# Message sorting in groups of 256 edges: 3 slots, 104 block rows, four sorts a step, and the hid product after the edge products

**Profile.** The page is one execution under the profiler, slowest core; times in us unless marked ns, Lnnn a source line. Parts: engine busy times, 40 slices in busy tenths (PEclk is TensorE's granted clock), DMA queues, the critical chain, the costliest instruction groups (busy, mean ns, idle before and its releaser), DMA issues. The chain is left out here.

```text
span 8641.8 us, 309506 instructions
## 1 busy us (share of the span) xinstructions
PE 6887.1 (80%) x97278; PEld 4345.3 (50%) x97278; DVE 8001.4 (93%) x25314; ACT 2084.1 (24%) x6204; POOL 1838.1 (21%) x2436
## 2 busy tenths in 40 slices
PE   1783888888888887888866888888888888888887
PEld 1212666666666664333325666666666666433332
DVE  7798999999999998999987999999999999999998
ACT  0001444444444442000002333333333333100000
POOL 0001333333333331000002333333333333200000
PEclk9999999999999999999988999999999999999999
DMA  4003222222222222222213333333333333211111
GB/s 160 2 1 132 72 72 72 72 72 72 72 72 72 72 72 75 74 76 76 74 58 91 89 88 89 88 89 88 89 88 89 89 89 89 64 44 42 43 43 41
DMA packets 517541, 637.83 MB, mean 74 GB/s; under 512 B 299502, under 2 KB 302925, under 8 KB 516330
## 3 DMA queue, kind: packets, MB, share of 16 engines
q1 hardware_dynamic: 452141, 492.47, 23.0%
q0 software_dynamic: 64480, 142.48, 5.0%
q10 hardware_dynamic: 720, 0.92, 0.0%
HBM read 465.02 MB, written 170.04 MB: 73 GB/s over the span
## 5 line engine op out<-in xcount | busy, mean ns | idle before, releaser
L1057 POOL DMA_INDIRECT mail<-arena,dest_idx x1612 | 1659.1, 1029 | 3671.1 <-ACT arena L1175 3602.9
L1360 PE MATMUL sort_ps<-parts,arena 128*128 128x100 bf16 x32240 | 1724.0, 207 | 858.5 <-DVE arena L1637 855.0
L1678 DVE TENSOR_SCALAR arena<-ramp,number 128x500 bf16<-128x500 f16 x7500 | 2028.3, 345 | 142.1 <-PE weight_ps L1390 46.5
L1390 PE MATMUL weight_ps<-arena 128*85 128x500 bf16 (+1 forms) x7500 | 1851.3, 379 | 377.5 <-DVE arena L1678 337.7
L1360 PEld LDWEIGHTS sort_ps<-parts,arena 128*128 128x128 bf16 x32240 | 1536.3, 96 | 1008.1 <-issue 1007.7
L1637 DVE TENSOR_SCALAR arena<-ramp,pos 128x640 bf16<-128x640 f16 x6448 | 2043.1, 379 | 0.0
L1609 DVE TENSOR_TENSOR arena<-weight_ps,factor 128x240 f32<-128x240 f32 (+1 forms) x3224 | 1373.8, 441 | 184.6 <-PE weight_ps L1348 170.0
L1390 PEld LDWEIGHTS weight_ps<-arena 128*85 128x85 bf16 (+1 forms) x7500 | 731.2, 112 | 1475.9 <-issue 1026.2
L1348 PE MATMUL weight_ps<-arena,hidden 64*128 64x120 f32 (+1 forms) x12896 | 1453.9, 323 | 1.3 <-issue 1.3
L1348 PEld LDWEIGHTS weight_ps<-arena,hidden 64*128 64x128 f32 x12896 | 937.6, 186 | 742.1 <-issue 657.0
L1617 DVE TENSOR_REDUCE parts<-arena 128x80 f32<-128x480 f32 (+1 forms) x1612 | 1180.1, 732 | 27.8
(11 more groups left out here) (216 smaller groups left out, 3756.5 us busy)
## 6 DMA issues: line engine op xcount, KB each, us to landing
attr<-in_attr SPq DMA_DIRECT2D x1612, 96.0 KB
place_row<-place_rows SPq DMA_DIRECT2D x403, 256.0 KB, 3.3
arena<-mail SPq DMA_DIRECT2D x150, 550.0 KB, 3.6
arena<-mail SPq DMA_DIRECT2D x150, 312.5 KB, 2.9
mail<-arena,dest_idx POOLq DMA_INDIRECT x1612, 2.9
window<-node SPq DMA_DIRECT2D x403, 33.0 KB, 1.8
slot_row<-slot_rows SPq DMA_DIRECT2D x806, 12.0 KB, 2.5
mail<-zero SPq DMA_DIRECT2D x25, 440.0 KB
```

Source lines behind the costliest of these rows:

```text
L1057: nc.gpsimd.indirect_dma_start(mail[:, :], bass.IndirectOffsetOnAxis(dest_idx[:, 2 * s.odd + c:2 * s.odd + c + 1], 0), box[:, 2 * s.odd + ...
L1360: mm = nc.tensor.matmul(sort_ps[:, k * SORTED:(k + 1) * SORTED], one_hot[:, c, t, k * P:(k + 1) * P], upper[:, s.odd, c * PAIRS + t, M0:M0 ...
L1390: mm = nc.tensor.matmul(tally_ps[0:PARTS, odd, 0:IN_BUCKET], mail_in[:, k % 3, i * BATCH + j, 0:PARTS], spread_hot[:, m % 2, j, :], start= ...
L1678: ins = nc.vector.tensor_scalar(spread_hot[:, m % 2, j, :], ramp[:, 0:IN_BUCKET], number[:, k % 2, i * BATCH + j:i * BATCH + j + 1], None, ...
```

**Starting point.**

- median of 3 runs: 8646.84 us
- the profiled execution: time, span: 8643.6 us, 8641.8 us
- VectorE (DVE) busy: 8001.4 us (93%)
- TensorE (PE) busy: 6887.1 us (80%)
- ScalarE (ACT) busy: 2084.1 us (24%)
- GpSimd (POOL) busy: 1838.1 us (21%)
- 700 to 3600 us (most of layer 1): DVE, PE busy: 2684.55, 2364.01 of 2900 us
- 3600 to 4700 us (mostly the tally of layer 1): 962.47, 847.07 of 1100 us
- 4700 to 8000 us (most of layer 2): 3203.40, 2786.91 of 3300 us
- sort matmuls (PE L1360): 32240, 1724.0 us busy

**Task.**

```python
w = relu(edge_attr @ w1 + b1) @ w2 + b2              # per edge, NS*NS + NS*NV = 320 weights
x = node_attr[dst]                                   # NS = 16, NV = 4
msg_s = einsum('ei,eij->ej', x, wa) / sqrt(NS)
msg_v = einsum('ei,eij,ec->ejc', x, wb, sh1) / sqrt(NS)
out = seg_mean(concat([msg_s, msg_v]), src, N)       # then batch norm: s0, v0
# layer 2: new weights, s = s0[dst], v = v0[dst]
msg = (einsum('ei,eij->ej', s, wa) + einsum('eic,ec,eij->ej', v, sh1, wb) / sqrt(3)) / sqrt(NS + NV)
result = x + batch_norm(seg_mean(msg, src, N))
```

**Modification.** Every step has four sorts of 256 edges in place of two of 512. A row of mail holds 3 messages in place of 5, and a sort sends 104 rows in place of 128. The one-hot rows have 3 x 104 = 312 columns in place of 640; a sort is 6 matmuls with 128 moving columns, in place of 20 with 100. On TensorE the sorts are spread between the edge products, and the hid product of the next step comes after the fourth edge product. The tally reads 7 chunks of 21 messages a partition and bucket in place of 6 of 25, through two buffers in place of three. The tables of the preparation have 1612 groups in place of 806.

```diff
-SLOTS = 5
+SLOTS = 3
+BLOCKS = 104
+SORT_TILES = 2
+SORTS = TILES // SORT_TILES
-CHUNKS, CH_GROUPS = 13, 62
+CHUNKS, CH_GROUPS = 13, 124
+HALVES, HALF_GROUPS = 2 * CHUNKS, CH_GROUPS // 2
-PIECES = ((0, 16), (16, 32), (32, 47), (47, 62))
+PIECES = tuple((lo, min(lo + 18, CH_GROUPS)) for lo in range(0, CH_GROUPS, 18))
-ROOM, LEAST = 3840, 3328
+ROOM, LEAST = 6272, 5760
-SORTED = 100
-PER_CHUNK, CHUNKS_IN = 5, 6
-BATCH = 5
+SORTED = 128
+PER_CHUNK, CHUNKS_IN = 7, 7
+BATCH = 7
...
-                for c in range(CHUNKS):
+                for c in range(HALVES):
                     dve.wait_ge(tiles_in[c % 2], 32 * (c // 2 + 1))
                     nc.vector.scalar_tensor_tensor(out=moved_tile[c % 2], in0=start_tile[c % 2], scalar=part,
...
-        one_hot = carve(0, 2 * PAIRS * SLOTS * P, BF16)...
-        mail_in = carve(2560, 3 * PER_CHUNK * SLOTS * RC, BF16)...
+        one_hot = carve(0, TILES * SLOTS * BLOCKS, BF16)...
+        mail_in = carve(3500, 2 * PER_CHUNK * SLOTS * RC, BF16)...
...
# open_mail (sync engine)
-                        after(sp, tallied, (b * CHUNKS_IN + k - 2) * BATCHES)
+                        after(sp, tallied, (b * CHUNKS_IN + k - 1) * BATCHES)
...
# fill_box (ScalarE)
-                        nc.scalar.copy(dest_idx[:, 2 * s.odd + c:2 * s.odd + c + 1], dest[:, bass.ds(s.n * 2 + c, 1)])
-                        nc.scalar.copy(box[:, 2 * s.odd + c, :].rearrange("p (k r) -> p k r", r=RC),
-                                       sort_ps[:, 0:SLOTS * SORTED]...
+                        if c == 0:
+                            for k in range(SORTS):
+                                after(act, mailed[SORTS * s.odd + k], 16 * s.half)
+                            nc.scalar.copy(dest_idx[:, s.odd, :], dest[:, bass.ds(s.n * SORTS, SORTS)])
+                        after(act, sorted_done, SORTS * s.n + c + 1)
+                        nc.scalar.copy(
+                            box[0:BLOCKS, SORTS * s.odd + c, :].rearrange("p (k r) -> p k r", r=RC),
+                            sort_ps[0:BLOCKS, 0:SLOTS * SORTED]...
...
# sort_messages (TensorE)
                         for k in range(SLOTS):
-                            for t in range(PAIRS):
-                                mm = nc.tensor.matmul(sort_ps[:, k * SORTED:(k + 1) * SORTED],
-                                                      one_hot[:, c, t, k * P:(k + 1) * P],
-                                                      upper[:, s.odd, c * PAIRS + t, M0:M0 + SORTED],
+                            for t in range(SORT_TILES):
+                                mm = nc.tensor.matmul(sort_ps[0:BLOCKS, k * SORTED:(k + 1) * SORTED],
+                                                      one_hot[:, c, t, k * BLOCKS:(k + 1) * BLOCKS],
+                                                      upper[:, s.odd, c * SORT_TILES + t, M0:M0 + SORTED],
...
# the step of TensorE; early, late = range(SORTS // 2), range(SORTS // 2, SORTS)
                     def body(s):
-                        edge_product(s, 0)
-                        edge_product(s, 1)
-                        if s.has_prev and s.prev().has_prev:
-                            sort_messages(s.prev().prev(), 1)
+                        for j, c in enumerate(late):
+                            edge_product(s, j)
+                            if s.has_prev and s.prev().has_prev:
+                                sort_messages(s.prev().prev(), c)
                         if s.has_next:
                             key_product(s.next())
                         edge_product(s, 2)
+                        edge_product(s, 3)
+                        if s.has_prev:
+                            sort_messages(s.prev(), 0)
                         if s.has_next:
                             hidden_product(s.next())
-                        edge_product(s, 3)
                         if s.later(2):
                             pick_slots(s.later(2))
                         if s.has_prev:
-                            sort_messages(s.prev(), 0)
+                            sort_messages(s.prev(), 1)
...
# positions (VectorE)
-                        for t in range(PAIRS):
-                            ins = nc.vector.tensor_scalar(one_hot[:, c, t, :], ramp[:],
-                                                          s.cols(pos, c * PAIRS + t, 1), None, ALU.is_equal)
+                        for t in range(SORT_TILES):
+                            ins = nc.vector.tensor_scalar(one_hot[:, c, t, :], ramp[:, 0:SLOTS * BLOCKS],
+                                                          s.cols(pos, c * SORT_TILES + t, 1), None, ALU.is_equal)
```

More of the change, by code:

```diff
@@ L98 @@
 RC1, RC2 = 3 * F1 + 4, 3 * F2 + 2
-SORTED = 100
-PER_CHUNK, CHUNKS_IN = 5, 6
-BATCH = 5
+SORTED = 128
+SPANS = tuple((lo, min(lo + SPLIT, GROUPS)) for lo in range(0, GROUPS, SPLIT))
+PER_CHUNK, CHUNKS_IN = 7, 7
+BATCH = 7
 BATCHES = PER_CHUNK * SLOTS // BATCH
@@ L107 @@
 ARENA = 10700
-MAIL_ROWS = BUCKETS * ROOM + 4 * P
+MAIL_ROWS = BUCKETS * ROOM + 2 * SORTS * P
 assert BUCKETS * BUCKET_COLS == NODE_COLS and CHUNKS * CH_GROUPS == GROUPS and ROOM == P * PER_CHUNK * CHUNKS_IN
-assert BATCHES * CHUNKS_IN % 2 == 0 and CHUNKS_IN % 3 == 0 and BUCKETS % 2 == 1
+assert BATCHES * CHUNKS_IN % 2 == 1 and CHUNKS_IN % 2 == 1 and BUCKETS % 2 == 1
 def after(eng, sem, value):
@@ L337, in order_edges @@
         picked_rank = [room_c[:, k * 512:k * 512 + 500] for k in range(2)]
-        start_tile = [v[:, 0:CH_GROUPS * (BUCKETS + 1)] for v in (room_a, room_b)]
-        step_tile = [v[:, CH_GROUPS * (BUCKETS + 1):2 * CH_GROUPS * (BUCKETS + 1)] for v in (room_a, room_b)]
+        start_tile = [v[:, 0:HALF_GROUPS * (BUCKETS + 1)] for v in (room_a, room_b)]
+        step_tile = [v[:, HALF_GROUPS * (BUCKETS + 1):2 * HALF_GROUPS * (BUCKETS + 1)] for v in (room_a, room_b)]
         moved_tile = [room_c[:, k * 1612:(k + 1) * 1612] for k in range(2)]
@@ L354, in order_edges @@
         blocks = sb("blocks", [BUCKETS, GROUPS])
-        running = [sb(f"running{k}", [BUCKETS, GROUPS]) for k in range(2)]
+        scanned = keep["target"][:].bitcast(F32).rearrange("p (k g) -> p k g", k=2)
+        running = [scanned[0:BUCKETS, k, :] for k in range(2)]
         begin = sb("begin", [BUCKETS, GROUPS])
@@ L358, in order_edges @@
         starts = sb("starts", [BUCKETS + 1, GROUPS])
-        changes = sb("changes", [BUCKETS + 1, GROUPS])
+        changes = scanned[0:BUCKETS + 1, (GROUPS - 1).bit_length() % 2 ^ 1, :]
         starts_b = sb("starts_b", [BUCKETS + 1, GROUPS], BF16)
@@ L401, in _ @@
                 sp.dma_start(dram["starts"].rearrange("c b g -> b c g"),
-                             starts[:].rearrange("b (c g) -> b c g", c=CHUNKS)).then_inc(sorted_out, 16)
+                             starts[:].rearrange("b (c g) -> b c g", c=HALVES)).then_inc(sorted_out, 16)
                 sp.dma_start(dram["changes"].rearrange("c b g -> b c g"),
-                             changes[:].rearrange("b (c g) -> b c g", c=CHUNKS)).then_inc(sorted_out, 16)
+                             changes.rearrange("b (c g) -> b c g", c=HALVES)).then_inc(sorted_out, 16)
                 sp.wait_ge(fit_done, 1)
@@ L446, in _ @@
                 pe.wait_ge(folded, 2)
-                for k, (lo, hi) in enumerate(halves):
+                for k, (lo, hi) in enumerate(SPANS):
                     mm = nc.tensor.matmul(out_ps[0:BUCKETS + 1, k, 0:hi - lo], under[:], blocks[:, lo:hi],
@@ L463, in _ @@
                     for n, (lo, hi) in enumerate(PIECES):
-                        for t in range(4):
-                            after(pe, rank_used, 16 * c + 4 * n + t - 3)
-                            out = rank_ps[:, t, 0:BUCKETS * (hi - lo)]
+                        for t in range(SORT_TILES):
+                            m = RANKS * c + SORT_TILES * n + t
+                            after(pe, rank_used, m - 3)
+                            out = rank_ps[:, m % 4, 0:BUCKETS * (hi - lo)]
                             nc.tensor.matmul(out, thousand[:], row[:, :, lo:hi], start=True, stop=False)
                             for u in range(t):
-                                nc.tensor.matmul(out, every[:], hot[:, :, 4 * lo + u:4 * hi:4],
+                                nc.tensor.matmul(out, every[:], hot[:, :, SORT_TILES * lo + u:SORT_TILES * hi:SORT_TILES],
                                                  start=False, stop=False)
-                            nc.tensor.matmul(out, before[:], hot[:, :, 4 * lo + t:4 * hi:4],
+                            nc.tensor.matmul(out, before[:], hot[:, :, SORT_TILES * lo + t:SORT_TILES * hi:SORT_TILES],
                                              start=False, stop=True).then_inc(ranked, 1)
@@ L506, in _ @@
                 then(nc.vector.memset(only_last[:, BUCKETS:BUCKETS + 1], 1.0))
-                for r in range(4):
-                    then(nc.vector.memset(trash[:, r::4], float(BUCKETS * ROOM + P * r)))
+                for r in range(2 * SORTS):
```

(50 more changed lines are left out.)

132 lines of the change are left out of this document (71 added, 61 removed).

**Forecast.** VectorE, busy 8001 of 8642 us, was taken to bound the kernel nearly everywhere. The terms -390 - 110 - 40 + 65 = -475 us gave 8170 us, range 8000 to 8370.

**After the run.** The edit cost 0.69% of the run time.

The changed kernel took 8705.24 us (median of 4 runs, 8697.92 to 8715.48) against 8646.11 us before: a ratio of 1.0069, 95% interval 1.0051 to 1.0086. It is slower by 59 us; forecast were 475 us less.

A forecast was written before the change was run, and what follows sets the result against it.

The forecast's parts named there:

- A comparison loses about 60 ns, 390 us in all.: VectorE's 6448 one-hot comparisons shrink from 640 to 312 columns, saving 60 ns each, 390 us.
- With hid moved behind the last product the wait goes; 110 us.: First layer: VectorE's 0.52 us wait for the last edge product, queued behind hid, goes; counted as 110 us less.
- Preparation, 65 us more.: Tables of starts take 26 rounds in place of 13, each 3.14 + 1.90 us: 65 us more; other changes about cancel.
- Tally, 40 us less.: Tally: 147 spreads a bucket in place of 150, 150 fewer at 270 ns: 40 us less.
- The strongest way to lose.: Sort bank handovers stall PE 0.5 us more a step, two-buffer mail loads show 0.6 us: about 8780 us; slower 0.09.

**Why the prediction was wrong.**

**The main cause.** The forecast took VectorE's saved work as saved time, and had VectorE's wait for the edge products (TensorE's four products a step, which VectorE chooses from) fall by 110 us. The work fell as forecast, but that wait rose by 468 us: VectorE stood still ahead of the choice of products for 184.6 us before the change and 652.4 us after. That ate the gain. Two things made the wait grow.

The first is TensorE's clock. The granted clock in the two edge loops was 1.00 before and 0.96 and 0.92 after. At 1.2 GHz the hid product, which makes the hidden activations, took 1.97 in place of 1.07 us, and VectorE waited. Giving TensorE 1024 columns a step that nobody reads, in waits that it had anyway, brought the clock back to 1.00 and the changed kernel from 8705 to 8415 us, 231 us below the 8646 of before; the same columns did nothing for the kernel before (8647 against 8642 us), whose clock was full. In the loops they gave back 282 us. Some 220 of these lie in steps with a slow stretch or next to one, and are the clock's. The other 60 lie in steps of layer 1 that ran at full clock without the columns too (6.18 us, 6.02 with them). The prediction had costed every matmul at the clock that it read, and no term or rival asked whether TensorE would keep it. Why the clock falls stays open.

The second is the order on TensorE, at full clock. With the columns and the clock at 1.00, VectorE still waited 369.8 us, twice as long as before, and 8415 us is above the whole forecast range (8000 to 8370). In layer 2 this is shown by a run: with edge products 0 and 1 made ahead of both late sorts, and no columns, the loop ran at clock 1.00 and took 2669.7 us, against 2973.8 in the changed order and 2874.6 before. In layer 1 the same order was slower (6.37 against 6.18 us a step at full clock); there the wait for relu is read from the trace, and no run removes it.

The Trainium skill, "TensorE: Matmul & The Clock Gate", section "A second HAM failure mode: psum-queue depth-cycling", tells of a kernel whose TensorE idles briefly between groups of matmuls, over and over, and whose clock swings between the two levels for it. This case's trace agrees that the clock swings in a stream with short waits: in layer 2 of the changed kernel TensorE waited 0.84 us for comparisons ahead of a sort, the clock fell 1.1 us later, and 66 of 402 steps took 8.5 to 9 us. It doesn't show that the waits are the reason: waits of over 0.8 us stand in about half of the steps (199), and the kernel before had longer ones (up to 1.24 us in layer 1) at a clock of 1.00.

**"A comparison loses about 60 ns, 390 us in all."** Right in the work: 379 to 307 ns, 72 ns on each of 6448, and 467 us less busy time of that group (2043.1 to 1575.9). Wrong in what it is worth: in the loops all of VectorE was busy 374 us less (2398.6 + 2828.1 before, 2207.3 + 2645.4 after), yet the loops got 94 us longer; with the columns, and so the clock at 1.00, they got 188 us shorter (5440.2 to 5252.2).

**"With hid moved behind the last product the wait goes; 110 us."** This is the step that failed. The wait for that product went (152 us in layer 1 before, 0.2 us after), but came back as waits for products 0 and 1: 218 and 127 us in layer 1, 175 and 130 us in layer 2, counted in the trace. Product 0 waits in layer 1 for relu, ScalarE's activation of hid, which now starts late (TensorE stands idle 222 us there). Product 1 stands behind a sort, and in layer 2 that sort itself waits for VectorE's comparisons (262 us; in layer 1 it is 0.5). The forecast had asked whether TensorE's sum of work fits the step (5.7 against 5.6 us) and not in which order each product is ready. It also had the sorts of a step shrink from 2.1 to 1.7 us; at full clock a sort took 0.52 us, so four took 2.1, and TensorE was busy 5.30 us in a step of layer 1 at full clock, as before (5.33). Part of these waits belongs to the half clock: with the columns 120 and 73 us are left in layer 1, 73 and 103 us in layer 2. The new place of hid isn't at fault: with products 0 and 1 first, putting hid back took the steps of layer 1 at full clock from 6.37 to 6.82 us, and VectorE waited 1.01 us for product 3.

**Preparation, 65 us more.** It was 90 us (774.1 to 864.5). The two groups of the tables of starts doubled as forecast (40.8 to 81.6 us, 24.7 to 49.4 us), 65 us; VectorE was busy 87 us more in all, so the other 21 or so are in what was said to cancel.

**Tally, 40 us less.** It was 132 us (1122.1 to 1059.0 and 1124.8 to 1056.3). VectorE is busy 27 us less in each layer, mostly by the fewer spreads; the rest is VectorE standing still less. The batches of 7 in place of 5 may have brought that; no run changes them alone. The two buffers in place of three, feared as a way to lose, cost nothing that shows: VectorE waited for a load of mail only at the start of each tally, 26 us in all, against 23 us before. So this term was wrong too, by 92 us to the kernel's advantage.

**The strongest way to lose.** It named four changes of hands of the one sort bank, 0.5 us more a step. TensorE's waits for the box copies are 101 us in layer 1, 0.25 us a step, and 0.6 us in all of layer 2: a small part. It took the right engine and mostly the wrong reason.

**What to carry to other kernels.**

When an engine is relieved, ask what the others' clocks and orders were resting on: a matmul engine that shares the step can lose its clock though its waits get shorter, and then a gain on the bounding engine turns into waits. Read the granted clock by stage before reading anything else, and compare orders only among steps at the same clock. A cheap test is to give TensorE work that nobody reads, in a wait that it has anyway, in the kernel before as well. Then compare the steps that ran at full clock with and without that work, since it can act in other ways than by the clock: here it saved 60 us so in layer 1, and in another order it cost 136 us in layer 2. The best order needn't be the same in two layers with different sizes.

**What the runs showed of the hardware.**

The longest wait of TensorE inside a loop was 1.24 and 1.53 us in the two layers before, at a full clock, and 0.68 and 1.01 us after, with a falling one: the length of a single wait didn't foretell the falls. Nor did the busy share: TensorE was busy 84 and 85% of the loops before, and 86 and 88% after. Making edge products 0 and 1 ahead of the late sorts changed the mean granted clock of the loops from 0.96 and 0.92 to 0.84 and 1.00; putting hid back between products 2 and 3 changed it to 0.56 and 0.64, and the time from 8705 to 10412 us in the fastest execution. What in the stream of matmuls decides it wasn't measured.

A product that follows a wait of TensorE can start later than one that follows other matmuls. In layer 1, at full clock, product 0 started 0.36 us after the end of relu when TensorE had stood idle for it (0.58 us on average), and 0.27 us after it when the columns had filled the wait. The reason wasn't measured.
